# First block's neighbour attention: scores as 16 products per query tile, four heads by 32 queries in the weight columns, in place of 64

## The chip, the cores and the metric

One core of one Trainium2 chip runs the whole program. The metric is the device time of an execution in microseconds (us); lower is better. The engines are TensorE (PE; its weight loads have rows of their own, PEld), VectorE (DVE), ScalarE (ACT), GpSimd (POOL) and SyncE (SP), which here only issues transfers.

## What is computed

The input is one sequence of 2048 rows of width 128. Four blocks follow each other: an attention block "a", a feed-forward block with its own local attention, a grouped attention "b", and the feed-forward block again. The change touches one part of block "a", its window attention. There are 16 heads of width 8, and every query sees the 65 keys from 32 before it to 32 behind it:

```python
def _window_attention(q, k, v, rel_bias):
    qh = q.reshape(B, S, N_HEADS, HEAD_DIM).transpose(0, 2, 1, 3)
    ...
    def score_step(_, w):
        off = w - HALF
        ks = jax.lax.dynamic_slice_in_dim(kp, w, S, axis=2)
        s = jnp.einsum('bhsd,bhsd->bhs', qh, ks) * scale
        s = s + rel_bias[off + WINDOW][None, :, None]
        valid = (pos + off >= 0) & (pos + off < S)
        s = jnp.where(valid[None, None, :], s, -jnp.inf)
        return (None, s)
    ...
    attn = jax.nn.softmax(scores, axis=0)
```

Everything is float32.

## The kernel before, in words

The program is a row of phases, each a block in which every engine has its own written order of instructions and waits on semaphores; at a phase's end the engines meet. Block "a" has: two normalisations, the projections (`a_project_phase`), an addition, the window attention (`a_band_phase`, tiles `aw_...`), and the gate with the output projection (`a_gate_phase`, tiles `ag_...`).

The window attention goes over the sequence in 16 tiles t of 128 queries, and a tile has four blocks b of W = 32 queries; a block needs N = 96 keys (32 + 2 x 32). The 16 heads are cut into four quarters q: heads 4q to 4q+3 lie in SBUF partitions 32q to 32q+31. A product contracts over these 32 partitions; that only one of the four heads counts is reached with `g.qm`, which holds the queries four times, each copy i with three of every four heads set to zero (the ACT's `evacuate` in `a_project_phase`, L389). So a product with copy i of quarter q gives the scores of head 4q+i.

For one tile the steps are:

- `add` on DVE (L538), in two halves of eight heads: adds the bias of relative positions `g.relb`, which also carries the mask of the 96 keys down to the 65. For the first and last tile a second addition (L544) masks the keys outside the sequence with `g.edge`.
- `negate` on DVE (L553): the negated row maximum of each head, again in two halves.
- `exp` on ACT (L591): 16 activations of 128x96, in four quarters of four.
- `turn` on PE (L494): four transposes for each quarter into one of two banks of `aw_psT`; `keep` copies each to `aw_pts`, quarters 0 and 2 on ACT (L597), 1 and 3 on DVE (L559).
- `weigh` on PE (L506): 64 products of the transposed probabilities (32 weight columns) with the values and a column of ones (9 moving columns), 128 pairs in the profile.
- `norm` on DVE (L564, L567), `turn_out` on PE (L514), `finish` on ACT (L602).

`aw_psS` holds one tile only: `score(t+1)` waits until both additions of tile t are done. The orders by hand are, for step i:

```python
# PE:  turn_out(i-3), turn(i-1,2), turn(i-1,3), score(i+1), turn(i,0), turn(i,1), weigh(i-1)
# DVE: add(i,0), negate(i,0), keep(i-1,1), add(i,1), negate(i,1), keep(i-1,3), norm(i-2)
# ACT: exp(i-1,2), keep(i-1,0), exp(i-1,3), keep(i-1,2), exp(i,0), exp(i,1), finish(i-3)
```

SP moves the values into four shifted copies at the phase's start. The program of this phase is written out for all tiles, with no loop.

Of the kernel before, what the change touches and what calls it, by code (L numbers as in the profile page):

```python
# [15 lines left out]
ACT = mybir.ActivationFunctionType  # L16
ALU = mybir.AluOpType
AX = mybir.AxisListType

P = 128  # L20
D = 128
S = 2048
NT = S // P
BANK = 512
HALO_A, HALO_F = 32, 64
NEG = -1.0e30

A_HEADS, A_HD = 16, 8
F_HEADS, F_HD, F_INNER, F_DEPTH = 8, 64, 512, 2
HID = int(D * 4 * 2 / 3)  # L30
HID_CUTS = [(0, 128), (128, 128), (256, HID - 256)]
# [74 lines left out]
def bc(ap, axis, n):  # L106

    ap = ap.unsqueeze(axis)
    shape = list(ap.shape)
    shape[axis] = n  # L110
    return ap.broadcast_to(shape)
# [147 lines left out]
def a_project_phase(nc, g, hT, weights, ahead):  # L259
# [3 lines left out]
    with ExitStack() as ctx:  # L263
        m = Space(nc, ctx, "ap")
        w6, cols, rows = weights
# [111 lines left out]
        @block.scalar  # L377
        def _(act):
            act.wait_ge(shifted, 1)

            def exp(t, s):
                act.wait_ge(kneg_done, t + 1)
                wait(act, featured, t - 1)
                act.activation(kexp[:, s, :], kneg[:, s, :], ACT.Exp).then_inc(kexped, 1)

            def evacuate(c, s):
                act.wait_ge(q_done, 3 * c + 1)
                for i in range(4):
                    last = act.activation(g.qm[:, i, c * BANK:(c + 1) * BANK], psQ[:, 0, :], ACT.Identity,  # L389
                                          bias=shift[:, i:i + 1], scale=gain[:, i:i + 1])  # L390
                last.then_inc(q_evac, 1)
                act.wait_ge(q_done, 3 * c + 2)
                act.activation(g.klocT[:, HALO_A + c * BANK:HALO_A + (c + 1) * BANK], psQ[:, 1, :], ACT.Identity,
                               bias=cols[:, 1:2]).then_inc(q_evac, 1)
                act.wait_ge(q_done, 3 * c + 3)
                wait(act, q_kept, c - 1)
                act.activation(qb[:, s, :], psQ[:, 2, :], ACT.Identity, bias=cols[:, 2:3]).then_inc(q_evac, 1)

            def query_exp(c, s):
                act.wait_ge(qneg_done, c + 1)  # L400
                wait(act, q_kept, c - 1)
                act.activation(qexp[:, s, :], qneg[:, s, :], ACT.Exp).then_inc(qexped, 1)

            for i in range(NT):
                exp(i, i % 2)
                if i % 4 == 1:
                    evacuate(i // 4, (i // 4) % 2)
                if i % 4 == 3:
                    query_exp(i // 4, (i // 4) % 2)
# [19 lines left out]
        self.finished = sem("finished")  # L429

A_BLOCK = 32
A_SPAN = A_BLOCK + 2 * HALO_A

def a_band_phase(nc, g, k):
# [5 lines left out]
    with ExitStack() as ctx:  # L442
# [15 lines left out]
        def part(i):  # L458
            return slice(i * W, (i + 1) * W)
# [16 lines left out]
        @block.tensor  # L476
        def _(pe):
            def score(t):

                wait(pe, k.added, 2 * t)  # L480
                for i in range(4):
                    for b in range(4):
                        at = t * P + b * W
                        for q in range(4):
                            last = pe.matmul(psS[part(b), q, i * N:(i + 1) * N], g.qm[part(q), i, at:at + W],  # L485
                                             g.klocT[part(q), at:at + N], start=True, stop=True)
                last.then_inc(k.scored, 1)

            def turn(t, q):

                pe.wait_ge(k.exped, 4 * t + q + 1)
                wait(pe, (k.kept_act, k.kept_dve)[q % 2], 2 * t + q // 2)
                for j in range(4):
                    last = pe.transpose(psT[0:N, q % 2, j * P:(j + 1) * P], probs[:, t % 2, 4 * q + j, :], g.ident[:])  # L494
                last.then_inc(k.transposed, 1)

            def weigh(t):

                pe.wait_ge(k.kept_act, 2 * t + 2)
                pe.wait_ge(k.kept_dve, 2 * t + 2)  # L500
                wait(pe, k.normed, t)
                if t % 4 == 0:
                    pe.wait_ge(k.v_moved[t // 4], 80)
                for h in range(H):
                    for b in range(4):
                        last = pe.matmul(out3[part(b), h, :], pts[0:N, t % 2, h, part(b)], g.v4[0:N, b, t, h, :],  # L506
                                         start=True, stop=True)
                last.then_inc(k.weighed, 1)

            def turn_out(t):  # L510

                pe.wait_ge(k.normed, t + 1)
                wait(pe, k.finished, t)
                pe.transpose(psW[:, 0:P], on[:, t % 2, :], g.ident[:]).then_inc(k.turned, 1)  # L514

            score(0)
            for i in range(NT + 3):
                if 3 <= i:
                    turn_out(i - 3)
                if 1 <= i <= NT:  # L520
                    turn(i - 1, 2)
                    turn(i - 1, 3)
                if i + 1 < NT:
                    score(i + 1)
                if i < NT:
                    turn(i, 0)
                    turn(i, 1)
                if 1 <= i <= NT:
                    weigh(i - 1)

        @block.vector
        def _(dve):
            def add(t, half):

                cut = slice(8 * half, 8 * half + 8)
                dve.wait_ge(k.scored, t + 1)
                wait(dve, k.exped, 4 * (t - 2) + 2 * half + 2)
                ins = dve.tensor_tensor(biased[:, t % 2, cut].rearrange("p (q i) n -> p q (i n)", q=2),  # L538
                                        psS[:, 2 * half:2 * half + 2, 0:4 * N],
                                        g.relb[:, cut].rearrange("p (q i) n -> p q (i n)", q=2), ALU.add)  # L540
                ins.then_inc(k.added, 1)
                if t in (0, NT - 1):
                    dve.wait_ge(k.added, 2 * t + half + 1)
                    dve.tensor_tensor(biased[:, t % 2, cut], biased[:, t % 2, cut], bc(g.edge[:, min(t, 1), :], 1, 8), ALU.add)\  # L544
                       .then_inc(k.edged, 1)

            def negate(t, half):

# [183 lines left out]
def attention_a(nc, g, dram, tables):  # L732
    with ExitStack() as ctx:
# [2 lines left out]
        hT = m.sb("hT", [P, S])  # L736
        zn = m.sb("zn", [P, NT, D])
        g.v4 = m.sb("v4", [P, 4, NT, A_HEADS, A_HD + 1])
        g.qm = m.sb("qm", [P, 4, S])
        g.klocT = m.sb("klocT", [P, S + 2 * HALO_A])  # L740
        g.qlinT = m.sb("qlinT", [P, S])
        g.winT = m.sb("winT", [P, S])
        g.KV = m.sb("KV", [P, D])
        g.KS = m.sb("KS", [P, P])
        g.relb = m.sb("relb", [P, A_HEADS, A_SPAN])
        g.edge = m.sb("edge", [P, 2, A_SPAN])
        g.hmask = m.sb("hmask", [P, 4])
        ln = m.sb("ln", [P, 2])
        loaded, padded = m.sem("loaded"), m.sem("padded")
        with nc.Block() as block:  # L750
# [9 lines left out]
            def _(pool):  # L760
# [16 lines left out]
        wo = m.sb("wo", [P, D])  # L777
        gate_cols = m.sb("gate_cols", [P, 2])
        bo = m.sb("bo", [P, D])
        ahead = [(g.edge[:], dram["edge"]), (g.relb[:], dram["relb"]),  # L780
                 (wg1[:], dram["wg1"].rearrange("(c p) n -> p c n", p=P)), (wg2[:], dram["wg2"]), (wo[:], dram["wo"]),
                 (gate_cols[:, 0:1], dram["bg1"].unsqueeze(1)), (gate_cols[:, 1:2], dram["bg2"].unsqueeze(1)),
                 (bo[:], dram["bo"].partition_broadcast(P))]
# [1068 lines left out]
def constants():  # L1852

    f = np.float32
    half = np.arange(0, F_HD, 2, dtype=f)
    inv = (f(1.0) / np.power(f(10000.0), half / f(F_HD))).astype(f)
    t = np.arange(S, dtype=f)
    fr = (t[:, None] * inv[None, :]).astype(f)
    b = ((half + f(0.4 * F_HD)) / f(1.4 * F_HD)).astype(f)
    scale = np.power(b[None, :], ((t - S // 2) / f(32.0)).astype(f)[:, None]).astype(f)  # L1860
    cos, sin = np.cos(fr).astype(f), np.sin(fr).astype(f)
    tab = np.zeros((S, 4, F_HD), f)
    for j, sc in enumerate((scale, f(1.0) / scale)):
        gain = f((8.0, 1.0)[j])
        tab[:, j] = gain * np.concatenate([cos * sc, cos * sc], 1)
        tab[:, 2 + j] = gain * np.concatenate([-sin * sc, sin * sc], 1)
    r2, c2 = np.arange(P)[:, None] % HALO_F, np.arange(P)[None, :]
    band = np.where((c2 >= r2) & (c2 <= r2 + HALO_F), 0.0, NEG).astype(f)
    band0 = np.where((c2 >= HALO_F) | (np.arange(P)[:, None] >= HALO_F), band, f(NEG)).astype(f)
    edge = np.zeros((P, 2, A_SPAN), f)  # L1870
    edge[:A_BLOCK, 0, :HALO_A] = NEG
    edge[P - A_BLOCK:, 1, A_SPAN - HALO_A:] = NEG
    hmask = (np.arange(D)[:, None] // A_HD % 4 == np.arange(4)[None, :]).astype(f)
    return {"tables": tab, "bandmask": np.stack([band, band0], 1), "edge": edge, "hmask": hmask}

def band_of(rel_bias):

    r, c = np.arange(P)[:, None] % A_BLOCK, np.arange(A_SPAN)[None, :]
    inside = (c >= r) & (c <= r + 2 * HALO_A)  # L1880
    at = np.where(inside, c - r + HALO_A, 0)
    rows = rel_bias[at]
    return np.ascontiguousarray(np.where(inside[:, :, None], rows, np.float32(NEG)).transpose(0, 2, 1))

# [14 lines left out]
```

## Time and profile before

| | |
|---|---|
| median of 3 runs | 2562.07 us (2561.87 to 2562.1) |
| the profiled execution | 2559.6 us, its span 2557.8 us |
| window attention, in the profile | from 88.4 to 225.2 us of the span |
| PE, DVE, ACT busy over the span | 87%, 74%, 68% |
| PE, DVE, ACT busy in the window attention | 97.8, 91.25, 89.08 of 136.8 us |

The times in the rows are microseconds from the span's start. A row of the timeline merges neighbouring instructions of one kind, so "x50" are 50 instructions, and the number in square brackets is the time in which the engine was idle before them, with the work that ended it. "issue" there means that the engine waited for nothing that the profile shows. PEclk is the granted TensorE clock as a share of 2.4 GHz, 0.5 being 1.2 GHz.

### The profile page before, as it was taken

What the parts mean: (1) busy time and instruction counts of PE and PEld (TensorE: products, weight loads), DVE (VectorE), ACT (ScalarE), POOL (GpSimd) and SP (SyncE); (2) the same over time, 40 slices, a digit from 0 to 9 for tenths busy, and PEclk for the clock granted to TensorE, in tenths of its full rate; (3) what the DMA queues carried; (4) which work ended last, traced back from release to release, by engine and by line L of the source; (5) the groups of instructions that cost most, each with busy time, mean ns of one, the idle gap of its engine ahead of it and who ended that gap; (6) DMA issues with size and microseconds to landing.
All of it is one profiled execution on the core that took longest, in us unless ns stands there. A gap on an engine that the chain in (4) does not pass through costs nothing. (4 is left out here: it accounts for less than half of the span.)

```text
span 2557.8 us, 48888 instructions
## 1 busy us (share of the span) xinstructions
PE 2215.5 (87%) x18008; PEld 1184.0 (46%) x18008; DVE 1903.8 (74%) x2680; ACT 1729.8 (68%) x3665; POOL 1583.7 (62%) x994
## 2 busy tenths in 40 slices
PE   3677479887867999999999999999999957888797
PEld 1464247745763333333333333333333324675486
DVE  6767797687674777778878878778788649668775
ACT  3663388677752777777777777777777739777785
POOL 3000382274220999899889998899999969226622
PEclk9888799998986999999999999999999979899898
DMA  2100002001200000000000000000000010210021
GB/s 81 44 5 2 28 1 64 20 14 32 52 24 0 1 1 1 1 1 1 1 1 1 1 1 1 1 1 1 1 1 1 1 28 1 51 33 14 22 48 32
DMA packets 37699, 39.11 MB, mean 15 GB/s; under 512 B 14724, under 2 KB 26136, under 8 KB 37464
## 3 DMA queue, kind: packets, MB, share of 16 engines
q1 hardware_dynamic: 37464, 35.98, 5.7%
q8 instruction: 147, 2.41, 0.4%
q14 instruction: 88, 0.72, 0.1%
HBM read 15.52 MB, written 1.05 MB: 6 GB/s over the span
## 5 line engine op out<-in xcount | busy, mean ns | idle before, releaser
L1541 POOL TENSOR_TENSOR bh_acc<-bh_acc,bh_pt 128x1024 f32<-128x1024 f32 x448 | 1059.2, 2364 | 106.7 <-ACT bh_pt L1776 50.8
L1678 DVE TENSOR_REDUCE bh_mx<-bh_psM 128x2 f32<-128x1024 f32 x512 | 622.2, 1215 | 249.5 <-PE bh_psM L1574 249.5
L1776 ACT ACTIVATE bh_pt<-bh_psS 128x1024 f32<-128x1024 f32 x512 | 496.8, 1022 | 275.6 <-PE bh_psS L1589 274.8
L1601 PE MATMUL bh_psO<-bh_pt,bh_v 128*64 128x512 f32 x2048 | 495.7, 605 | 0.0
L1589 PE MATMUL bh_psS<-bh_qT,bh_kT 64*128 64x512 f32 x2048 | 484.2, 591 | 1.4 <-ACT bh_psS L1764 1.4
L1764 ACT COPY bh_psS<-bh_row 128x1024 f32<-128x1024 f32 x321 | 324.9, 1030 | 0.0
L1574 PE MATMUL bh_psM<-bh_kr,bh_qr 64*128 64x512 f32 x1024 | 268.1, 518 | 20.9 <-DVE bh_mx L1678 16.6
L1589 PEld LDWEIGHTS bh_psS<-bh_qT,bh_kT 64*128 64x128 f32 x2048 | 193.9, 186 | 142.2 <-issue 94.5
L1711 DVE COPY bh_psS<-bh_row 128x1024 f32<-128x1024 f32 x191 | 232.7, 1219 | 30.1 <-ACT bh_pt L1776 30.0
L1574 PEld LDWEIGHTS bh_psM<-bh_kr,bh_qr 64*128 64x128 f32 x1024 | 105.0, 186 | 307.1 <-issue 302.4
L1601 PEld LDWEIGHTS bh_psO<-bh_pt,bh_v 128*64 128x64 f32 x2048 | 124.2, 136 | 221.4 <-issue 203.1
L1690 DVE RECIPROCAL bh_psW<-bh_psW 128x128 f32<-128x128 f32 x128 | 121.5, 953 | 26.1 <-PE bh_psW L1612 26.1
L203 POOL TENSOR_SCALAR f0n_var<-f0n_var 128x4 f32<-128x4 f32 x4 | 1.5, 379 | 201.7 <-DVE f0n_var L188 201.7
L1537 POOL TENSOR_TENSOR bh_acc<-bh_pt 128x1024 f32<-128x1024 f32 x32 | 75.8, 2368 | 67.7 <-ACT bh_pt L1776 67.7
L591 ACT ACTIVATE aw_probs<-aw_biased,aw_nb 128x96 f32<-128x96 f32 x256 | 73.0, 365 | 10.8 <-DVE aw_nb L553 10.8
L1755 ACT COPY bh_row<-bh_psW 128x512 f32<-128x512 f32 x64 | 37.5, 586 | 56.9 <-PE bh_psW L1632 56.9
L1219 ACT ACTIVATE f00b_probs<-f00b_psS,f00b_nb,f_rn 128x128 f32<-128x128 f32 x128 | 56.6, 464 | 14.9 <-DVE f00b_nb L1165 14.9
L1219 ACT ACTIVATE f10b_probs<-f10b_psS,f10b_nb,f_rn 128x128 f32<-128x128 f32 x128 | 56.6, 464 | 14.8 <-DVE f10b_nb L1165 14.8
L1219 ACT ACTIVATE f11b_probs<-f11b_psS,f11b_nb,f_rn 128x128 f32<-128x128 f32 x128 | 56.6, 465 | 14.1 <-DVE f11b_nb L1165 14.1
L1219 ACT ACTIVATE f01b_probs<-f01b_psS,f01b_nb,f_rn 128x128 f32<-128x128 f32 x128 | 56.6, 464 | 13.2 <-DVE f01b_nb L1165 13.2
L1152 POOL TENSOR_TENSOR f11b_probs<-f11b_probs,f11b_rs 128x512 f32<-128x512 f32 x16 | 16.7, 1041 | 67.6 <-DVE f11b_rs L1173 67.6
L1152 POOL TENSOR_TENSOR f00b_probs<-f00b_probs,f00b_rs 128x512 f32<-128x512 f32 x16 | 16.7, 1041 | 66.8 <-DVE f00b_rs L1173 66.8
(463 smaller groups left out, 4353.2 us busy)
## 6 DMA issues: line engine op xcount, KB each, us to landing
f_wqkv<-in_wqkv SPq DMA_DIRECT2D x6, 768.0 KB, 4.2
f00b_vs<-f_V SPq DMA_DIRECT2D x32, 128.0 KB, 2.4
f01b_vs<-f_V SPq DMA_DIRECT2D x32, 128.0 KB, 2.4
f10b_vs<-f_V SPq DMA_DIRECT2D x32, 128.0 KB, 2.4
f11b_vs<-f_V SPq DMA_DIRECT2D x32, 128.0 KB, 2.4
g_tab<-in_tables SPq DMA_DIRECT2D x1, 2048.0 KB, 9.0
f_w<-in_w SPq DMA_DIRECT2D x4, 341.0 KB
a_v<-a_v SPq DMA_DIRECT2D x8, 144.0 KB, 2.7
```

Of the source, the lines that this page charges most:

```text
L591: last = act.activation(probs[:, t % 2, h, :], biased[:, t % 2, h, :], ACT.Exp, bias=nb[:, t % 2, h:h + 1])
L1219: last = act.activation(probs[:, u % 2, h, :], psS[:, u % 2, h % 2, h // 2 * P:(h // 2 + 1) * P], ACT.Exp, bias=nb[:, u % 2, h:h + 1], sca ...
L1537: pool.tensor_tensor(acc[:, j % 2], pt[:, (n - 1) % RING], pt[:, n % RING], ALU.add)\
L1541: pool.tensor_tensor(acc[:, j % 2], acc[:, j % 2], pt[:, n % RING], ALU.add).then_inc(k.summed, 1)
L1574: last = pe.matmul(psM[:, h, :], qr[half[h], j % 3, q * P:(q + 1) * P], kr[half[h], group(j) % 2, c * BANK:(c + 1) * BANK], start=True, st ...
L1589: last = pe.matmul(psS[:, 2 * (n % 2) + h, :], kT[half[h], group(j) % 2, kt * P:(kt + 1) * P], qT[half[h], j % 3, :], start=False, stop=Tr ...
L1601: last = pe.matmul(psO[half[h], :], v[:, kt, gr * B_HD:(gr + 1) * B_HD], pt[:, n % RING, h, :], start=kt == 0, stop=kt == KEYS - 1)
L1678: dve.tensor_reduce(mx[:, j % 2, q, :, c], psM[:], axis=AX.X, op=ALU.max).then_inc(k.topped, 1)
L1690: dve.reciprocal(psW[:, cut], psW[:, cut]).then_inc(k.inverted, 1)
L1711: dve.tensor_copy(psS[:, 2 * (n % 2):2 * (n % 2) + 2, :], row[:, j % 2]).then_inc(k.filled_dve, 1)
L1764: act.copy(psS[:, 2 * (n % 2):2 * (n % 2) + 2, :], row[:, j % 2]).then_inc(k.filled_act, 1)
L1776: act.activation(pt[:, n % RING], psS[:, 2 * (n % 2):2 * (n % 2) + 2, :], ACT.Exp).then_inc(k.exped, 1)
```

## The change

One product now takes all four copies i as its weight columns: 4 x 32 = 128 columns (head within the quarter, query), so one product for each b and q, 16 in a tile. Its output has head and query in the partitions, and the blocks b side by side in the free dimension. For this `g.qm` is laid out by blocks, and what follows uses index 4q+b where it had the head: the bias `g.relb` has a row for every (head, query) and four quarters in place of 16 heads, and is read four times over b; `weigh` takes its probabilities from partition columns of head h % 4. The masking of the keys outside the sequence becomes an in-place addition on the 2x32 columns that they are, and `g.edge` and its load are gone.

```diff
@@ a_project_phase, ACT
-                    last = act.activation(g.qm[:, i, c * BANK:(c + 1) * BANK], psQ[:, 0, :], ACT.Identity,
+                    last = act.activation(g.qm[:, c * BLOCKS_A:(c + 1) * BLOCKS_A, i, :],
+                                          psQ[:, 0, :].rearrange("p (k r) -> p k r", r=A_BLOCK), ACT.Identity,
                                           bias=shift[:, i:i + 1], scale=gain[:, i:i + 1])
@@ a_band_phase, PE
-                for i in range(4):
-                    for b in range(4):
-                        at = t * P + b * W
-                        for q in range(4):
-                            last = pe.matmul(psS[part(b), q, i * N:(i + 1) * N], g.qm[part(q), i, at:at + W],
-                                             g.klocT[part(q), at:at + N], start=True, stop=True)
+                for b in range(4):
+                    at = t * P + b * W
+                    for q in range(4):
+                        last = pe.matmul(psS[:, q, b * N:(b + 1) * N], g.qm[part(q), 4 * t + b].rearrange("p i r -> p (i r)"),
+                                         g.klocT[part(q), at:at + N], start=True, stop=True)
...
-                        last = pe.matmul(out3[part(b), h, :], pts[0:N, t % 2, h, part(b)], g.v4[0:N, b, t, h, :],
+                        last = pe.matmul(out3[part(b), h, :], pts[0:N, t % 2, h // 4 * 4 + b, part(h % 4)], g.v4[0:N, b, t, h, :],
@@ a_band_phase, DVE
-                ins = dve.tensor_tensor(biased[:, t % 2, cut].rearrange("p (q i) n -> p q (i n)", q=2),
-                                        psS[:, 2 * half:2 * half + 2, 0:4 * N],
-                                        g.relb[:, cut].rearrange("p (q i) n -> p q (i n)", q=2), ALU.add)
-                ins.then_inc(k.added, 1)
+                four = biased[:, t % 2, cut].rearrange("p (q b) n -> p q b n", q=2)
+                dve.tensor_tensor(four, psS[:, 2 * half:2 * half + 2, 0:4 * N].rearrange("p q (b n) -> p q b n", b=4),
+                                  bc(g.relb[:, 2 * half:2 * half + 2], 2, 4), ALU.add).then_inc(k.added, 1)
                 if t in (0, NT - 1):
                     dve.wait_ge(k.added, 2 * t + half + 1)
-                    dve.tensor_tensor(biased[:, t % 2, cut], biased[:, t % 2, cut], bc(g.edge[:, min(t, 1), :], 1, 8), ALU.add)\
-                       .then_inc(k.edged, 1)
+                    outside = four[:, :, 0, 0:HALO_A] if t == 0 else four[:, :, 3, N - HALO_A:N]
+                    dve.tensor_scalar(outside, outside, NEG, None, ALU.add).then_inc(k.edged, 1)
@@ attention_a
-        g.qm = m.sb("qm", [P, 4, S])
+        g.qm = m.sb("qm", [P, S // A_BLOCK, 4, A_BLOCK])
-        g.relb = m.sb("relb", [P, A_HEADS, A_SPAN])
-        g.edge = m.sb("edge", [P, 2, A_SPAN])
+        g.relb = m.sb("relb", [P, 4, A_SPAN])
-        ahead = [(g.edge[:], dram["edge"]), (g.relb[:], dram["relb"]),
+        ahead = [(g.relb[:], dram["relb"]),
```

The order of the steps stays. On PE, at the third step of the window attention (the names are as in the list above, the count is of products as the program writes them), it was:

```order
L485 MATMUL aw_psS<-a_klocT,a_qm 32x96 x64
L494 MATMUL aw_psT<-g_ident,aw_probs 96x128 x8
L506 MATMUL aw_psO<-a_v,aw_pts 32x9 x64
L514 MATMUL aw_psW<-g_ident,aw_on 128x128
L494 MATMUL aw_psT<-g_ident,aw_probs 96x128 x8
```

and is now:

```order
L486 MATMUL aw_psS<-a_klocT,a_qm 128x96 x16
L495 MATMUL aw_psT<-g_ident,aw_probs 96x128 x8
L507 MATMUL aw_psO<-a_v,aw_pts 32x9 x64
L515 MATMUL aw_psW<-g_ident,aw_on 128x128
L495 MATMUL aw_psT<-g_ident,aw_probs 96x128 x8
```

A quarter of the score products stands there, each with 128 output partitions in place of 32; the rest is as it was.

On DVE, at the first tile, where the keys before the sequence are masked, it was:

```order
L538 TENSOR_TENSOR aw_biased<-aw_psS,a_relb 128x768
L544 TENSOR_TENSOR aw_biased<-aw_biased,a_edge 128x768
L553 TENSOR_REDUCE aw_nb<-aw_biased 128x8
L538 TENSOR_TENSOR aw_biased<-aw_psS,a_relb 128x768
L544 TENSOR_TENSOR aw_biased<-aw_biased,a_edge 128x768
```

and is now:

```order
L540 TENSOR_TENSOR aw_biased<-aw_psS,a_relb 128x768
L545 TENSOR_SCALAR aw_biased<-aw_biased 128x2x32
L553 TENSOR_REDUCE aw_nb<-aw_biased 128x8
L540 TENSOR_TENSOR aw_biased<-aw_psS,a_relb 128x768
L545 TENSOR_SCALAR aw_biased<-aw_biased 128x2x32
```

The masking works on 64 elements of a partition in place of 768; the additions keep their size.

## Rows read from the trace of the kernel before

**Rows 1.** Busy time, instructions and clock by stretch: the window attention whole, below its header.

```profile
core 0: us, PE busy (x) PEld busy (x) DVE busy (x) ACT busy (x) POOL busy (x), PEclk, DMA share, GB/s
88.40:225.20 136.80, 97.80 (x4368) 80.07 (x4368) 91.25 (x132) 89.08 (x304) 0.00 (x0) 0.86 0.09 24
```

**Rows 2.** The same view: start, one tile, another at low clock, end.

```profile
88.40:102.70 14.30, 9.40 (x403) 7.54 (x404) 10.58 (x13) 7.84 (x28) 0.00 (x0) 0.66 0.69 182
...
117.60:125.10 7.50, 5.45 (x274) 4.52 (x275) 5.47 (x8) 5.72 (x21) 0.00 (x0) 1.00 0.03 8
...
142.50:150.30 7.80, 7.80 (x274) 6.64 (x275) 5.50 (x9) 4.49 (x16) 0.00 (x0) 0.57 0.02 4
...
208.40:225.20 16.80, 11.46 (x420) 9.14 (x419) 9.65 (x16) 8.96 (x31) 0.00 (x0) 0.77 0.02 4
```

**Rows 3.** Groups by line, 100 to 255 us: busy, mean ns, idle before, releaser.

```profile
L485 PE MATMUL aw_psS<-a_klocT,a_qm 32*32 32x96 f32 x1792 | 28.9, 275 | 11.6 <-issue 11.5
...
L538 DVE TENSOR_TENSOR aw_biased<-aw_psS,a_relb 128x768 f32<-128x768 f32 x29 | 27.6, 950 | 22.9 <-PE aw_psS L485 18.5 <-ACT aw_probs L591 4.4
L506 PE MATMUL aw_psO<-a_v,aw_pts 96*32 96x9 f32 x2048 | 23.9, 182 | 18.4 <-issue 17.0 <-DVE aw_on L567 1.4
```

**Rows 4.** Timeline of PE: start, us, operation, count, [idle before <-releaser].

```profile
100.75 1.75 PE L485 MATMUL aw_psS<-a_klocT,a_qm 32*32 32x96 f32 x128
...
109.36 0.84 PE L485 MATMUL aw_psS<-a_klocT,a_qm 32*32 32x96 f32 x50 [1.40 <-issue]
110.14 1.08 PE L494 MATMUL aw_psT<-g_ident,aw_probs 128*96 128x128 f32 x8
...
112.84 0.68 PE L506 MATMUL aw_psO<-a_v,aw_pts 96*32 96x9 f32 x60 [0.94 <-issue]
...
114.59 0.91 PE L485 MATMUL aw_psS<-a_klocT,a_qm 32*32 32x96 f32 x58
116.51 1.08 PE L485 MATMUL aw_psS<-a_klocT,a_qm 32*32 32x96 f32 x70 [1.01 <-issue]
...
222.30 1.25 PE L506 MATMUL aw_psO<-a_v,aw_pts 96*32 96x9 f32 x128 [1.36 <-DVE aw_on L567]
```

**Rows 5.** DMA queues, 88 to 212 us: packets, MB, share of 16 engines.

```profile
q8 instruction: 31, 0.51, 1.8%
```

**Rows 6.** Timeline of ACT and DVE in one tile.

```profile
179.26 0.58 ACT L597 COPY aw_pts<-aw_psT 96x512 f32<-96x512 f32 x1 [1.99 <-PE aw_psT L494]
179.74 2.23 ACT L591 ACTIVATE aw_probs<-aw_biased,aw_nb 128x96 f32<-128x96 f32 x8
181.88 0.24 ACT L602 COPY a_winT<-aw_psW 128x128 f32<-128x128 f32 x1
182.02 1.17 ACT L591 ACTIVATE aw_probs<-aw_biased,aw_nb 128x96 f32<-128x96 f32 x4
...
183.01 0.96 DVE L538 TENSOR_TENSOR aw_biased<-aw_psS,a_relb 128x768 f32<-128x768 f32 x1 [2.13 <-PE aw_psS L485]
```

**Rows 7.** The page, costliest groups: two row groups of the array at work.

```profile
L1589 PE MATMUL bh_psS<-bh_qT,bh_kT 64*128 64x512 f32 x2048 | 484.2, 591 | 1.4 <-ACT bh_psS L1764 1.4
```

**Rows 8.** Timeline of PE: products on the whole array, 128 weight columns.

```profile
500.37 1.49 PE L1299 MATMUL f00m_psU<-f00m_hnT,f_w 128*128 128x128 f32 x12
501.70 0.83 PE L1307 MATMUL f00m_psF<-f_w,f00m_ug 128*128 128x128 f32 x6
```

**Rows 9.** Timeline of PE: a score at the lower clock.

```profile
148.21 2.04 PE L485 MATMUL aw_psS<-a_klocT,a_qm 32*32 32x96 f32 x128
```

**Rows 10.** Timeline, a small DVE operation before the window attention, and its start.

```profile
63.65 0.23 DVE L345 TENSOR_SCALAR ap_kneg<-ap_kb 128x128 f32<-128x128 f32 x1
...
91.92 0.96 DVE L544 TENSOR_TENSOR aw_biased<-aw_biased,a_edge 128x768 f32<-128x768 f32 x1
...
94.86 2.39 PE L485 MATMUL aw_psS<-a_klocT,a_qm 32*32 32x96 f32 x128 [3.98 <-DVE aw_biased L538]
...
97.29 0.96 DVE L538 TENSOR_TENSOR aw_biased<-aw_psS,a_relb 128x768 f32<-128x768 f32 x1 [0.43 <-PE aw_psS L485]
```

More of the change, by code:

```diff
@@ L28 @@
 A_HEADS, A_HD = 16, 8
+A_BLOCK = 32
+A_SPAN = A_BLOCK + 2 * HALO_A
+BLOCKS_A = BANK // A_BLOCK
 F_HEADS, F_HD, F_INNER, F_DEPTH = 8, 64, 512, 2
@@ L429, in __init__ @@
         self.finished = sem("finished")
-A_BLOCK = 32
-A_SPAN = A_BLOCK + 2 * HALO_A
 def a_band_phase(nc, g, k):
@@ L1869, in constants @@
     band0 = np.where((c2 >= HALO_F) | (np.arange(P)[:, None] >= HALO_F), band, f(NEG)).astype(f)
-    edge = np.zeros((P, 2, A_SPAN), f)
-    edge[:A_BLOCK, 0, :HALO_A] = NEG
-    edge[P - A_BLOCK:, 1, A_SPAN - HALO_A:] = NEG
     hmask = (np.arange(D)[:, None] // A_HD % 4 == np.arange(4)[None, :]).astype(f)
-    return {"tables": tab, "bandmask": np.stack([band, band0], 1), "edge": edge, "hmask": hmask}
+    return {"tables": tab, "bandmask": np.stack([band, band0], 1), "hmask": hmask}
 def band_of(rel_bias):
@@ L1882, in band_of @@
     rows = rel_bias[at]
-    return np.ascontiguousarray(np.where(inside[:, :, None], rows, np.float32(NEG)).transpose(0, 2, 1))
+    rows = np.where(inside[:, :, None], rows, np.float32(NEG)).transpose(0, 2, 1)
+    heads = np.arange(P)[:, None] // A_BLOCK + 4 * np.arange(4)[None, :]
+    return np.ascontiguousarray(rows[np.arange(P)[:, None], heads])
 def kernel(**inputs):
```

## The prediction

> **What bounds the kernel now.** I look first at how long the window attention is and how busy its engines are in it. It takes 136.8 us of 2557.8, and no engine is busy for more than 97.8 of them [rows 1]. Nothing else in the program is edited, so this stretch is all there is to win. Cut at the first addition of each tile, it consists of a start of 14.3 us, thirteen tiles from 102.7 to 208.4 us, and an end of 16.8 us that holds the last tile and the drain [rows 2]. The thirteen take 105.7 / 13 = **8.13 us a tile**.
>
> Next, what one tile needs of each engine. DVE: 5.47 to 5.50 us busy, mostly in eight instructions [rows 2]. ACT, by the starts of its rows: a copy is followed after 179.74 - 179.26 = 0.48 us, eight activations take 181.88 - 179.74 = 2.14, the small copy 0.14 [rows 6]; a tile has 16 activations, two copies and one small copy, so 2 x 2.14 + 2 x 0.48 + 0.14 = 5.4 us. PE: about 5.45 us at the full clock [rows 2]. So each could do a tile in 5.5 us, and the tile takes 8.13. Both DVE and ACT wait for PE: DVE's first addition waited 2.13 us for the score, ACT's copy 1.99 us for the transposes [rows 6], and over the stage DVE's additions waited 18.5 us for scores [rows 3].
>
> And PE waits for nothing that shows: 11.5 us before score products and 17.0 before weighing ones are put down to "issue" [rows 3]. The timeline tells what this is. PE stops at 109.36, 112.84 and 116.51, in the middle of uniform work [rows 4]. From the first stop to the second it does 50 score pairs, 8 of transposes and the 128 - 60 = 68 weighing pairs ahead of the stop, 126 in all; from the second to the third 60, 2, 8 and 58, 128. A pair is two instructions, so the stop comes each 254 to 256 instructions, whatever they are. The restarts lie 3.48 and 3.67 us apart, though the work between takes only 2.6. Over the thirteen tiles 13 x 274 / 127 = 28.0 such blocks [rows 2] took 105.7 us, **3.77 us a block**. In the same stage an instruction queue moved 31 packets, 0.51 MB, so 16.5 KB each [rows 5]: one packet in 4 us. I read this as PE's instructions arriving in blocks of 16 KB, with one block under way at a time, and 274 / 127 x 3.77 = 8.13 us is what a tile costs for that reason. The Trainium skill ("Runtime: NRT & Kernel Launch", Instruction fetch mechanics) has blocks of 256 instructions too, which the trace bears out; it also calls the cost of a block's end mostly hidden, which the trace contradicts here.
>
> **The change part by part.** *Instructions.* The score goes from 128 pairs to 32, a tile from 274 to 178, so to 178 / 127 = 1.40 blocks, 1.40 x 3.77 = 5.28 us. The fetch falls from the sole bound to just under the 5.5 us of DVE and ACT.
>
> *The score itself.* At the full clock 128 pairs took 1.75 us [rows 4]. No row has a product of 32 rows by 128 weight columns. From below: on the whole array with 128 weight columns, twelve pairs of 128 moving columns take 501.70 - 500.37 = 1.33 us, 0.111 us each [rows 8]; with 96 moving columns and four row groups side by side that is at best 0.111 x 96 / 128 / 4 = 0.021 us, 0.67 for 32. From above: no overlap, and the transposes' 0.135 us a pair (1.08 / 8, rows 4), 4.3 us. I take 0.03 us a pair, **1.0 us**, because the nearest row, 64 rows by 128 weight columns in two row groups, has 484.2 us busy for 2048 products that last 591 ns each [rows 7]: 0.236 us each, so they overlap fully two by two; four row groups in turn (q is the inner loop) should too. This gives PE 5.45 - 0.75 = 4.7 us a tile, under the others.
>
> *The tile at the full clock.* The loops close at 5.5 us: on ACT the order is written so that turn(i-1,2) hides behind an exp, and score(i+1) (1.0 us) fits between turn(i-1,3) and the end of DVE's copy and norm (1.1 us). On top comes what is left of the fetch. The 128 weighing pairs run in 1.25 us [rows 4], the other 50 pairs would spread over the other 4.25. A block that holds almost only weighing pairs is used up in 1.3 us and waits 2.4 for the next; one that holds the 50 lasts over 4 us and waits for nothing. Averaged over all positions of a block's start, the wait is about 0.48 us, times 1.40 is 0.67 a tile; slack takes 0.1 of it. So **6.1 us**.
>
> *The tile at the lower clock.* A tile there was 7.80 us long, PE busy throughout, clock 0.57 [rows 2], its score 2.04 us [rows 9]. With a score of some 1.6 us the tile is 7.4. The stage's mean clock was 0.86 [rows 1], so 28% of the time was at 1.2 GHz. PE's idle share will be about what it was (4.7 of 6.1 against 5.45 of 7.5), so I keep the 28%: 0.72 x 6.1 + 0.28 x 7.4 = 6.46 us. Thirteen tiles: 13 x (8.13 - 6.46) = **21.7 us**.
>
> *Start.* It runs at the lower clock mostly (0.66, rows 2), and here the chain is plain: score(0), addition, masking, reduction, addition, then score(1) waits for it [rows 10]. Two scores of 2.39 us become some 1.5, 1.8 us less. The masking of 0.96 us [rows 10] becomes an operation on 64 elements a partition; below, the 0.23 us of a 128-element one [rows 10], above, the same 0.96. I take 0.23, and one of them lies ahead of score(1): 0.7. Together **2.5**.
>
> *End.* Two maskings, 1.4 us, ahead of the last exps, then a chain of exps, transposes and weighing that is unchanged: **1.5**.
>
> *Moved or free.* The additions keep 768 elements, with the bias read four times over; the nearest row is their own 950 ns [rows 3], and I cost it at nothing; should the copied reading cost 10%, that is 0.2 us a tile on a near-bound engine, 3 us in all. ACT's writing of the queries in runs of 32 costs nothing by the same argument; it lies in another phase, 16 instructions. The smaller load of the bias lies far ahead of its use. PE's instructions shrink by 16 x 96 x 2 = 3072, twelve blocks of 256, so the loops behind stay where they were in their blocks.
>
> Sum: 21.7 + 2.5 + 1.5 = 25.7. From the profiled execution, 2559.6 us, that is 2533.9; the median of the runs shown lies 2.5 us above that execution, so 2562.1 - 25.7 = **2536.4 us**.
>
> **The rivals.**
> A, *the engines' own cycle, 5.6 us a tile*: the waits fall into slack, or the clock stays up. For it: the fetch needs only 5.28. Against: weighing is bunched. 13 x 2.53 + 4 = 36.9: 2525.
> B, *the fetch and the clock keep biting, 7.2 us a tile*: long waits behind the weighing let the clock fall more often, as it fell in several tiles before. 13 x 0.93 + 3.5 = 15.6: 2546.5.
> C, *the row groups do not overlap, slower*. A pair then costs the transposes' 0.135 us, the score 4.3 at full clock and 8.6 at the lower. PE becomes the bound: 3.7 + 4.3 = 8.0 us at full clock, 5.76 + 8.6 = 14.4 at the lower (7.80 - 2.04 = 5.76, rows 2, 9). With even a fifth of the time there, 0.8 x 8.0 + 0.2 x 14.4 = 9.3, 13 x 1.15 = 15 more, and 5 at the ends: 2582. It decides from about 0.107 us a pair, where 0.8 x (3.7 + 32w) + 0.2 x (5.76 + 64w) = 8.13. Against it stand rows 7, for it that loads of weights, not products, could be what queues. The Trainium skill ("TensorE: Matmul & The Clock Gate", LDWEIGHTS) speaks against this change: a load's time goes by columns, so a 32x128 load takes as long as a 128x128 one, an estimate of 107 ns at its figure, 3.4 us for the 32 loads if they came one after another; its section on packing small matmuls lets loads overlap when their row groups differ, as here.
> D, *another cause behind the "issue" stops*: if they do not go with the number of instructions, only the score's 0.75 us a tile is won where it is on the path: 13 x 0.5 + 4 = 10: 2552. Against it is the even count of 127 pairs.
>
> **How the numbers follow.** Forecast 0.62; A 0.12; B 0.17; C 0.04; D 0.03; the last 0.02 is that a tile is held by something unseen and nothing changes. The forecast's own bounds are 2530 to 2542 (a tile of 6.0 to 6.9 us); the range reaches to A's point and to B's beyond, 2524 to 2549, and leaves out C, part of D, and edges of A and B. A measurement of this kernel can tell about 0.2%, 5.1 us, from no change. Faster by more: all but C, no change and a corner of D, 0.93; within: 0.03; slower: 0.04.
>
> **What would show it.** Right: 32 pairs a score, done in 0.9 to 1.2 us at full clock; "issue" waits fewer, still about 127 pairs apart, and mostly ahead of or inside weighing; the additions' waits for scores down from 18.5 us to a few; a stage of about 111 us; DVE's and ACT's busy time unchanged except for the four maskings; some 12 fewer instruction packets. Wrong: a score above 2 us (C), a stage with stops at other counts (D), DVE instructions longer than 950 ns, a mean clock well below 0.86, or later phases of another length.

## The result

| | median | runs |
|---|---|---|
| before | 2561.97 us | 4, 2559.44 to 2562.1 |
| the change | **2537.89 us** | 4, 2536.27 to 2541.89 |
| ratio | 0.9911 | 95% interval 0.9893 to 0.9928 |

24 us or 0.9% faster; 2536.4 had been predicted, with a range of 2524 to 2549. The profiled execution of the changed kernel took 2537.95 us with a span of 2536.2 us, 21.6 us less span than before. Lines of the changed kernel are numbered one or two higher on PE (score L486, transposes L495, weighing L507), and the first addition is L540.

Busy time by stretch of the changed kernel: the window attention whole, then its start, thirteen tiles in one, and its end, cut where [rows 1, 2] are cut.

```profile
core 0: us, PE busy (x) PEld busy (x) DVE busy (x) ACT busy (x) POOL busy (x), PEclk, DMA share, GB/s
88.30:204.60 116.30, 94.18 (x2832) 78.50 (x2833) 87.34 (x132) 87.81 (x304) 0.00 (x0) 0.79 0.10 26
...
88.30:100.60 12.30, 8.70 (x115) 7.35 (x116) 8.92 (x12) 7.22 (x25) 0.00 (x0) 0.61 0.73 191
100.60:186.70 86.10, 70.86 (x2300) 59.34 (x2299) 70.15 (x105) 71.42 (x250) 0.00 (x0) 0.88 0.03 7
186.70:204.60 17.90, 14.62 (x420) 11.81 (x421) 8.27 (x17) 9.18 (x31) 0.00 (x0) 0.50 0.01 3
```

The stage went from 136.8 to 116.3 us [rows 1], which is 20.5 of the 21.6; what lies ahead of it and behind it kept its length to within 1 us (88.4 and 2332.6 us before, 88.3 and 2331.6 now). By parts: start 14.3 to 12.3, thirteen tiles 105.7 to 86.1 (8.13 to **6.62 us a tile**), end 16.8 to 17.9. The busy time of DVE and ACT over the thirteen tiles is 70.15 and 71.42, so 5.4 and 5.5 a tile, as before. PE does 2300 pairs in place of 3549, 96 fewer a tile, and runs 24% of this stretch at the lower clock (0.88).

Groups by line over the stage show where the idle time went (busy, mean ns of one, idle before it, releaser). The first row is the addition of the kernel before over its own stage, 88.4 to 225.2 us, because [rows 3] leave out the first 12 us; the others are of the change.

```profile
L538 DVE TENSOR_TENSOR aw_biased<-aw_psS,a_relb 128x768 f32<-128x768 f32 x32 | 30.4, 951 | 26.0 <-PE aw_psS L485 21.6 <-ACT aw_probs L591 4.4
...
L540 DVE TENSOR_TENSOR aw_biased<-aw_psS,a_relb 128x768 f32<-128x768 f32 x32 | 30.4, 949 | 7.4 <-PE aw_psS L486 7.4
L486 PE MATMUL aw_psS<-a_klocT,a_qm 32*128 32x96 f32 x512 | 25.3, 337 | 8.8 <-PEq L248 4.4 <-DVE aw_biased L540 3.2 <-issue 0.8
L507 PE MATMUL aw_psO<-a_v,aw_pts 96*32 96x9 f32 x2048 | 23.4, 184 | 11.6 <-issue 10.3 <-DVE aw_on L567 1.4
```

"issue" ahead of scores fell from 11.5 us to 0.8 and ahead of weighing from 17.0 to 10.3 [rows 3]; the additions' wait for scores fell from 21.6 to 7.4 over the whole stage. An addition costs 949 ns against 951: the bias read four times over is free.

Now the tiles one by one, in the same view.

```profile
129.10:134.50 5.40, 5.06 (x178) 4.17 (x178) 5.27 (x8) 5.40 (x20) 0.00 (x0) 1.00 0.01 3
134.50:142.70 8.20, 6.25 (x179) 5.43 (x179) 5.50 (x10) 5.60 (x21) 0.00 (x0) 0.79 0.02 4
142.70:148.10 5.40, 5.09 (x181) 4.10 (x179) 5.30 (x9) 5.40 (x20) 0.00 (x0) 1.00 0.01 3
```

Tiles of 5.4 us, in the two shown with ACT busy all the time, stand beside tiles of 8.2. The timeline of PE has the reason.

```profile
104.76 0.33 PE L507 MATMUL aw_psO<-a_v,aw_pts 96*32 96x9 f32 x9 [1.98 <-issue]
105.03 1.94 PE L495 MATMUL aw_psT<-g_ident,aw_probs 128*96 128x128 f32 x8
106.90 2.04 PE L486 MATMUL aw_psS<-a_klocT,a_qm 32*128 32x96 f32 x32
...
119.78 1.02 PE L486 MATMUL aw_psS<-a_klocT,a_qm 32*128 32x96 f32 x26 [0.21 <-issue]
...
134.38 1.08 PE L495 MATMUL aw_psT<-g_ident,aw_probs 128*96 128x128 f32 x8
135.38 1.16 PE L507 MATMUL aw_psO<-a_v,aw_pts 96*32 96x9 f32 x116
138.49 0.30 PE L507 MATMUL aw_psO<-a_v,aw_pts 96*32 96x9 f32 x12 [1.95 <-issue]
138.72 0.44 PE L515 MATMUL aw_psW<-g_ident,aw_on 128*128 128x128 f32 x1
138.96 1.91 PE L495 MATMUL aw_psT<-g_ident,aw_probs 128*96 128x128 f32 x8
140.80 1.79 PE L486 MATMUL aw_psS<-a_klocT,a_qm 32*128 32x96 f32 x32
...
146.16 1.15 PE L486 MATMUL aw_psS<-a_klocT,a_qm 32*128 32x96 f32 x32
```

Three of the stops: 1.98 us at 104.76, 0.21 at 119.78, 1.95 at 138.49, the last one twelve pairs before the end of a weighing. From the first to the second there are 377 pairs, and 377 again from the next one, at 124.80, to 138.49: three times 125.7, the distance of before the change (126 and 127 in [rows 4]). The two block ends in between cost little: the slower scores and transposes had filled the time, and the dearest of these ends, inside the score at 132.70, made it 1.74 us in place of 1.15. Behind the stops at 104.76 and 138.49 the transposes take 1.94 and 1.91 us in place of 1.08 and the score 2.04 and 1.79 in place of 1.15: the lower clock.

At the full clock the score is 1.15 us for 32 pairs, against 1.75 for 128 [rows 4]; wholly at the lower clock it is 2.04, against 2.39 for 128 [rows 10]. The 2.04 us of [rows 9] were only half at the lower clock, as the granted clock over the two old scores shows:

```profile
94.86:97.25 2.39, 2.39 (x129) 1.95 (x130) 1.89 (x2) 1.70 (x8) 0.00 (x0) 0.50 0.70 184
148.21:150.25 2.04, 2.04 (x130) 1.75 (x130) 1.14 (x3) 2.04 (x10) 0.00 (x0) 0.74 0.00 0
```

The instruction queue over the whole stage (packets, MB, share of 16 engines), before and then after:

```profile
q8 instruction: 34, 0.56, 1.8%
```

```profile
q8 instruction: 22, 0.36, 1.3%
```

Twelve packets of 16 KB fewer, as many as 16 x 192 = 3072 instructions are blocks of 256. The counts fit one by one: 4368 pairs are 34.1 blocks and moved 34 packets, 2832 pairs are 22.1 blocks and moved 22. The times fit too. Between 122 and 123 us this queue moved one packet of the 22,

```profile
q8 instruction: 1, 0.02, 7.9%
```

which began at 122.12; the stop of 2.11 us ended at 124.80, 2.7 us later. The trace shows the same at all eight stops of over 0.2 us in this stage: each ends 2.2 to 2.8 us after the start of a packet. In the kernel before, a packet started 1.1 to 1.4 us after the first restarts (106.74 after 105.33, 110.49 after 109.36), which makes up the 3.77 us a block. But 3.77 is a mean of that order and no constant: the block that began at 119.78 got its packet 2.3 us in, and the next block was there only after 5.0. Why the packet starts later there stays open.

### The profile page after: what moved, and what is told of

It reads as the page before. It is cut to its first block and busy times, and to the rows that moved or that the text cites. A ratio compares the mean times of both kernels' runs of the same rounds, so it can differ in the third digit from the quotient of the medians.

```text
span 2536.2 us, 45815 instructions
## 1 busy us (share of the span) xinstructions
PE 2210.1 (87%) x16472; PEld 1181.4 (47%) x16472; DVE 1899.9 (75%) x2680; ACT 1728.5 (68%) x3665; POOL 1583.9 (62%) x994
## 5 line engine op out<-in xcount | busy, mean ns | idle before, releaser
L1573 PE MATMUL bh_psM<-bh_kr,bh_qr 64*128 64x512 f32 x1024 | 268.1, 518 | 20.9 <-DVE bh_mx L1677 16.5
L1151 POOL TENSOR_TENSOR f10b_probs<-f10b_probs,f10b_rs 128x512 f32<-128x512 f32 x16 | 16.7, 1041 | 66.8 <-DVE f10b_rs L1172 66.8
```

The source lines that it names most:

```text
L1573: last = pe.matmul(psM[:, h, :], qr[half[h], j % 3, q * P:(q + 1) * P], kr[half[h], group(j) % 2, c * BANK:(c + 1) * BANK], start=True, st ...
```

## The experiments

In all of them a "tile" is the mean over the thirteen tiles between the first addition of tile 2 and that of tile 15. Two theories stood: F, PE's instructions arrive in blocks of about 127 pairs, one every 3.77 us where PE waits for each; W, what was won is PE's own work on the scores.

### Count put back: 48 tiny products behind each score

```diff
                         last = pe.matmul(psS[:, q, b * N:(b + 1) * N], ...
+                for b in range(4):
+                    for q in range(4):
+                        for j in range(3):
+                            last = pe.matmul(psS[part(j), q, 4 * N:4 * N + 1], g.qm[part(q), 4 * t + b, j],
+                                             g.klocT[part(q), t * P:t * P + 1], start=True, stop=True)
```

> The changed kernel with 48 more products behind each score (32 weight columns, one moving column, into unused columns of the score's banks): a tile is back at 274 pairs, with about 96 x 10 ns = 1.0 us more work of PE. Theory F (the instructions arrive in blocks, 3.77 us each): the tile goes back to 8.0 to 8.3 us, the stops come after every 127 pairs, the total to 2555 to 2563. Theory W (what was won is PE's work on the scores; the stops have another cause): the tile is 6.6 + at most 1.0 = 7.6 us, the total 2551 or less.

Measured: 2567.28 us (2564.66 to 2571.99), 1.0025 of before (interval 1.0015 to 1.0035). Its busy time by stretch, thirteen tiles:

```profile
104.10:213.90 109.80, 91.11 (x3550) 80.00 (x3551) 71.20 (x105) 71.55 (x245) 0.00 (x0) 0.77 0.02 4
```

```profile
119.77 1.00 PE L491 MATMUL aw_psS<-a_klocT,a_qm 32*32 32x1 f32 x96
120.70 1.08 PE L500 MATMUL aw_psT<-g_ident,aw_probs 128*96 128x128 f32 x8
121.71 0.59 PE L512 MATMUL aw_psO<-a_v,aw_pts 96*32 96x9 f32 x49
123.52 1.25 PE L512 MATMUL aw_psO<-a_v,aw_pts 96*32 96x9 f32 x79 [1.22 <-issue]
```

The tile is 109.8 / 13 = 8.44 us, above F's 8.0 to 8.3, and the total is above F's 2555 to 2563; W's 7.6 and 2551 are much further away. The 96 pairs took 1.00 us, as assumed, so with 1.0 us of work and 96 pairs the tile grew by 1.8. The excess over 8.13 goes with a clock of 0.77 against 0.90 before; that this is its whole cause was not tested.

### Work put back without the count: 4 full products behind each score

```diff
+                for q in range(4):
+                    last = pe.matmul(psS[:, q, 4 * N:4 * N + P], g.ident[:], g.klocT[:, 0:P], start=True, stop=True)
```

> The changed kernel with 4 more products behind each score, 128 weight columns and 128 moving columns on the whole array, into unused columns: 8 pairs, 8 x 0.111 = 0.9 us of PE's work at the full clock, almost no instructions. Theory F: the tile grows by 8 / 127 x 3.77 = 0.24 us and at most a little of the work, 6.7 to 7.1 us, total 2538 to 2545. Theory W: 6.6 + 0.9 = 7.5 us, total 2550.

Measured: 2544.08 us (2540.14 to 2547.55), 0.9929 of before (0.9914 to 0.9944). Start, thirteen tiles and end, and the added products:

```profile
88.30:104.80 16.50, 12.36 (x134) 10.88 (x131) 9.04 (x12) 8.19 (x29) 0.00 (x0) 0.65 0.61 160
104.80:190.30 85.50, 76.26 (x2406) 66.40 (x2405) 70.32 (x104) 71.42 (x247) 0.00 (x0) 0.96 0.02 4
190.30:206.65 16.35, 11.37 (x420) 9.08 (x419) 8.14 (x16) 8.87 (x30) 0.00 (x0) 0.76 0.02 5
```

```profile
115.57 1.16 PE L489 MATMUL aw_psS<-a_klocT,g_ident 128*128 128x128 f32 x8
```

A tile of 6.58 us, no longer than the change's 6.62, with about the same 1.0 us more for PE that the run before had. In this execution the count costs 1.8 us a tile and the work nothing. It was the fastest of the four, though: the median is 6.2 us above the change's, and if all of that fell on the tiles it would be 0.5 us for each, still under W's 0.9 (and 2544 under its 2550). So F stands, and W falls as the main cause; that the work is wholly free is not shown. The clock was 0.96 here, against 0.88, so some of the added work may have been paid by fewer stretches at 1.2 GHz. Between the two profiled executions it is 2.2 us of span, with a start of 16.5 us in place of 12.3 and an end of 16.35 in place of 17.9. Its stage moved 23 instruction packets; 2960 pairs are 23.1 blocks.

### The order of the score's products

```diff
-                for b in range(4):
-                    at = t * P + b * W
-                    for q in range(4):
+                for q in range(4):
+                    for b in range(4):
+                        at = t * P + b * W
```

> The changed kernel with q as the outer loop of the score and b as the inner: four products in a row lie in one row group. If the overlap of the row groups makes the score short, it goes from 1.15 us at the full clock to about 32 x 0.111 = 3.6 us, the tile to 7.5 to 8.5 us, total 2552 to 2565. If the array overlaps whatever the order, 1.15 us and 2538 stay.

Measured: 2564.56 us in a single run. PE in two tiles and the busy time over thirteen:

```profile
112.46 4.92 PE L486 MATMUL aw_psS<-a_klocT,a_qm 32*128 32x96 f32 x32
...
122.13 2.71 PE L486 MATMUL aw_psS<-a_klocT,a_qm 32*128 32x96 f32 x32
```

```profile
107.00:211.00 104.00, 101.27 (x2301) 90.95 (x2302) 70.59 (x105) 72.45 (x248) 0.00 (x0) 0.75 0.01 3
```

With four products in a row in one row group the same 32 pairs take 2.71 us in place of 1.15 at the full clock and 4.92 at the lower one; PE is busy for 101.27 of 104 us and is the bound, 8.00 us a tile. The whole gain is gone, with the same instructions. So rival C was real and one loop order away: its price came out at 2.71 / 32 = 0.085 us a pair, not 0.135, but half of these tiles' time was at the lower clock (0.75), where C had reckoned with a fifth. The Trainium skill ("TensorE: Matmul & The Clock Gate", Part 3, on packing small matmuls) says that weight loads overlap products in flight only when their row groups differ; the two orders, 1.15 and 2.71 us, agree.

### The weighing spread

```diff
-                if 1 <= i <= NT:
-                    turn(i - 1, 2)
-                    turn(i - 1, 3)
+                for q in (2, 3):
+                    if 1 <= i <= NT:
+                        turn(i - 1, q)
+                    if 2 <= i <= NT + 1:
+                        weigh(i - 2, q)
                 if i + 1 < NT:
                     score(i + 1)
-                if i < NT:
-                    turn(i, 0)
-                    turn(i, 1)
-                if 1 <= i <= NT:
-                    weigh(i - 1)
+                for q in (0, 1):
+                    if i < NT:
+                        turn(i, q)
+                    if 1 <= i <= NT:
+                        weigh(i - 1, q)
```

`weigh(t, q)` does the four heads of quarter q and waits for its own copy only; the first quarter waits for norm, the last one tells of the end.

> The changed kernel with each weighing cut into four quarters of 32 pairs that stand between the quarters of transposes, the last two in the next step: same instructions, spread evenly. Theory F in its simple form (a block is ready 3.77 us after the one before, so only bunched pairs wait): a block now lasts 127 / 178 x 5.5 = 3.9 us, the stops almost vanish, the tile is 5.5 to 5.9 us, the total 2524 to 2531. Rival: each block costs a fixed stop of about 2 us wherever it ends, so 6.5 us and 2537 stay; or the waits that the new order adds (PE behind DVE's norm ahead of each weighing) eat the gain, and waits for DVE show in place of the stops.

Measured: **2524.1 us** (2522.47 to 2524.44), 0.985 of before (0.9836 to 0.9865). The thirteen tiles, and a piece of PE:

```profile
100.50:171.70 71.20, 67.83 (x2302) 53.69 (x2301) 69.18 (x105) 70.17 (x247) 0.00 (x0) 1.00 0.03 7
```

```profile
118.77 0.60 PE L495 MATMUL aw_psT<-g_ident,aw_probs 128*96 128x128 f32 x4
119.30 0.37 PE L507 MATMUL aw_psO<-a_v,aw_pts 96*32 96x9 f32 x23
120.18 0.26 PE L507 MATMUL aw_psO<-a_v,aw_pts 96*32 96x9 f32 x9 [0.51 <-issue]
120.37 0.64 PE L495 MATMUL aw_psT<-g_ident,aw_probs 128*96 128x128 f32 x4
```

The tile is 5.48 us: DVE is busy for 69.18 and ACT for 70.17 of 71.2 us, so this is their bound. What is left of the stops is some half a microsecond. The granted clock is 1.00 through all thirteen tiles against 0.88 in the change. The same instructions in another order bring 13.8 us more, over half of what the change brought, and F in its simple form, a block ready 3.77 us after the one before, foretold the total and 5.5 us a tile, though that form is not exact, as the block of 5.0 us above shows. It beats both kernels and is the best version of this study.

### The weighing spread, but 64 score products

The same edit of the order in the kernel before.

> The kernel before, 64 score products, with only its weighing spread as in the run before this one. Theory F: 274 pairs a tile are 2.16 blocks, 8.1 us at 3.77 us each, and spreading has nothing to win, since all blocks wait already: tile 7.9 to 8.3 us, total 2556 to 2564. Rival (the order alone is what won, fewer products were not needed): PE's 5.45 us fit a tile of 5.5 to 6.0 us, total 2525 to 2533.

Measured: 2561.65 us (2559.05 to 2564.96), 0.9996 of before (0.9987 to 1.0006).

```profile
101.80:205.60 103.80, 82.25 (x3549) 63.47 (x3548) 70.78 (x105) 73.32 (x251) 0.00 (x0) 0.93 0.02 5
205.60:223.90 18.30, 13.09 (x420) 9.99 (x420) 9.66 (x16) 8.51 (x28) 0.00 (x0) 0.66 0.02 4
```

7.98 us a tile: with 28 blocks in thirteen tiles it is 103.8 / 28 = 3.7 us a block whatever the order. Fewer instructions are needed first, then the order pays.

### The weighing as 16 products

```diff
-                for h in range(H):
+                for h in range(0, H, 4):
                     for b in range(4):
-                        last = pe.matmul(out3[part(b), h, :], pts[0:N, t % 2, h // 4 * 4 + b, part(h % 4)], g.v4[0:N, b, t, h, :],
+                        last = pe.matmul(out3[:, h + b, :], pts[0:N, t % 2, h + b, :], g.v4[0:N, b, t, h, :],
```

> The changed kernel with 16 weighing products in place of 64: each takes all 128 columns of the transposed probabilities and the values of one head only, so three heads of four are weighed with the wrong values. A tile has 178 - 96 = 82 pairs, 0.65 of a block. Theory F: no stops, the tile at the 5.5 us of DVE and ACT, total about 2538 - 13 x 1.1 = 2524; the clock low more often, since PE needs only some 3.5 us a tile. Rival (something other than instruction blocks holds tiles of 8 us among those of 5.4): such tiles stay and the mean is 6.2 or more.

Measured: 2584.74 us in a single run; the expectation was wrong. The kernel leaves out the right values for three heads of four, and serves for its time alone. The thirteen tiles, and a weighing:

```profile
100.30:222.00 121.70, 121.58 (x1052) 113.34 (x1051) 71.02 (x105) 71.52 (x249) 0.00 (x0) 0.68 0.01 4
```

```profile
120.37 3.88 PE L507 MATMUL aw_psO<-a_v,aw_pts 96*128 96x9 f32 x32
```

No stop is left, as F says of 82 pairs, and the stage moved 10 packets where 1296 pairs are 10.1 blocks; but PE is busy for 121.58 of 121.7 us, so a stop would not be expected by any theory, and the rival of this run is not tested by it. Thirty-two pairs with nine moving columns take 3.88 us, 0.12 us each at a clock of 0.94, where 128 pairs with 32 weight columns took 1.25. I had priced a product by its moving columns. My reading, not tested by itself, is that these 96-row products leave no other row group to overlap with, and that the 128 weight columns then set the pace. The Trainium skill ("TensorE: Matmul & The Clock Gate", LDWEIGHTS) says that a load's time goes by its columns, not its rows; the 0.12 us are close to the 107 ns of its figure, while the 0.085 us a pair of the 32-row products in one row group lie below it. Gathering heads into the weight columns pays for the scores because their 32 rows leave four row groups to take in turn.

### The masking alone

```diff
-                    dve.tensor_tensor(biased[:, t % 2, cut], biased[:, t % 2, cut], bc(g.edge[:, min(t, 1), :], 1, 8), ALU.add)\
-                       .then_inc(k.edged, 1)
+                    outside = biased[0:W, 0, cut, 0:HALO_A] if t == 0 else biased[P - W:P, 1, cut, N - HALO_A:N]
+                    dve.tensor_scalar(outside, outside, NEG, None, ALU.add).then_inc(k.edged, 1)
```

> The kernel before with only the masking of the keys outside the sequence cut from 768 elements of a partition to 8 x 32, on the 32 partitions that need it. By the prediction's terms 0.7 us are won at the start and 1.4 at the end, 2 us of the total. Rival: the last tile's chain is held by ACT and PE, so that the end (16.8 us before) stays within 0.5 us, and only the start shows 0.7.

Measured: 2561.97 us in a single run, before 2562.78 us on the same chip. Start and end by stretch, and the masking:

```profile
88.30:101.80 13.50, 9.69 (x401) 7.84 (x402) 9.21 (x13) 7.76 (x27) 0.00 (x0) 0.65 0.67 174
...
208.00:225.70 17.70, 12.30 (x420) 9.90 (x421) 8.41 (x16) 8.74 (x30) 0.00 (x0) 0.67 0.02 4
```

```profile
91.73 0.28 DVE L545 TENSOR_SCALAR aw_biased<-aw_biased 32x256 f32<-32x256 f32 x1
```

0.96 us became 0.28, and the start 14.3 became 13.5: the 0.7 of the prediction is there. The end became longer, 17.7 against 16.8, and there the 1.4 us are not to be seen. Why not shows in the last tile, first of the kernel before, then of this run:

```profile
213.15 0.58 ACT L597 COPY aw_pts<-aw_psT 96x512 f32<-96x512 f32 x1 [2.54 <-PE aw_psT L494]
```

```profile
221.91 1.90 PE L506 MATMUL aw_psO<-a_v,aw_pts 96*32 96x9 f32 x128 [1.36 <-DVE aw_on L567]
```

ACT's exps of the last tile start behind a copy that waits for PE's transposes, and not for the masked scores. From the last tile's first addition to the last weighing both kernels take the same 13.92 us (208.38 to 222.30, 207.99 to 221.91): the maskings are off the path, as the rival said. The weighing and what follows take 3.8 us in place of 3.0, mostly because the weighing is at the lower clock, 1.90 us in place of 1.25 [rows 4].

## Why the prediction was right, and where it was not

- **The bound.** Right, and shown from both sides: the count alone brings the old time back, the work alone does not.
- **Small readings.** turn_out is one pair, so a tile had 273 pairs (4368 / 16) and has 177, and the distances between the first stops are 126 and 127 pairs; the working changes by less than 1%. In C the deciding price comes out at 0.105 us a pair, not 0.107.
- **The score at the full clock**, 1.0 us foretold, 1.15 measured; the row groups overlap, as [rows 7] suggested.
- **The tile at the lower clock** was mis-sized. The score there takes 2.04 us with 32 pairs; I had put 1.6. I had also read the 2.04 us of [rows 9] as a score at the lower clock, where only half of it was; wholly at the lower clock 128 pairs took 2.39. The change wins 0.35 us on a score at 1.2 GHz, and 0.6 at the full clock.
- **The tile**, 6.46 foretold, 6.62 measured. The waits that the working averaged to 0.6 us a tile exist as some 2 us in about every second or third tile and next to nothing in the others (5.4 us). The marked stops add up to 12.1 us over the thirteen tiles, 0.93 each: this term was too small, since a block can be longer in coming than 3.77 us. I had charged the clock with 28% of the time, from the whole stage; over the thirteen tiles it was 20% before (0.90) and 24% after (0.88). These errors partly cancel: 21.7 us foretold, 105.7 - 86.1 = 19.6 measured.
- **The start**: 2.5 foretold, 2.0 measured, but not of the terms that I had put. The two scores at the lower clock, 2.38 and 2.39 us, became 2.04 each, 0.7 us less together and not 1.8; the masking gave its 0.75; the rest is the third score, which runs at the full clock (1.75 to 1.15) and which I had left out.
- **The end**: 1.5 us shorter foretold, 1.1 longer measured. This step failed: the two maskings were taken to lie ahead of the last exps, and they do not. From the last tile's first addition to the last weighing it took 13.92 us before, 13.92 with the small maskings alone and 14.09 in the change. What follows took 3.0, 3.8 and 3.8 us, by the clock of the last weighing:

```profile
200.82 1.89 PE L507 MATMUL aw_psO<-a_v,aw_pts 96*32 96x9 f32 x128 [1.36 <-DVE aw_on L567]
```

In the change the copy ahead of the exps no longer waits behind a stop but behind transposes and weighing at the lower clock (0.50 over the whole end, 0.77 before), so nothing is won there either. In the other runs the end is 16.3 to 18.6 us, and 29 in the one with 16 weighing products.
- **The rivals.** A (5.6 us a tile) is what the spread order reached; it was out of the change's reach for the bunching named there. B, 7.2 us a tile, lies above the 6.62 measured, and with 24% in place of 20% at the lower clock there is little of its mechanism. C is refuted for this loop order and confirmed for the other. D is refuted by the two runs with count and work, and by the packets.
- The sum, 25.7, against 24.1 between the medians: start, tiles and end give 20.5 of the 21.6 us between the two spans; 1.1 lie outside the stage, and the rest is the scatter of runs (5.6 us within the change's four). In the stage the terms were 5.2 us too high together, so that the forecast lies only 1.5 us from the median is in part luck.
- **Its own signs.** The score, the stops' distance, the fewer packets and the unchanged DVE and ACT came as said. The stage is 116.3 us and not about 111, and its mean clock of 0.79 against 0.86, which I had named as a sign of being wrong, comes in large part from the end at 0.50.

## What to carry to other kernels

When an engine's idle time is put down to "issue", count its instructions between two stops: an even count means that the instructions themselves are late, and then the thing to save is their number, not their work. Once the number fits, spread the cheap ones evenly between the dear ones. More weight columns in one product are free only while the products of neighbouring instructions lie in different row groups.

## What the runs showed of the hardware that I had not expected

- Both stops of about 2 us on PE that are shown for the change were followed by the lower clock (transposes 1.94 and 1.91 in place of 1.08 us), while 13 tiles without long stops ran at 1.00. So a stop can be paid a second time in the work behind it. Not each one is: in the run with 4 full products a stop of 2.22 us had transposes at the full clock behind it.

```profile
162.60 0.30 PE L517 MATMUL aw_psW<-g_ident,aw_on 128*128 128x128 f32 x1 [2.22 <-issue]
162.74 1.04 PE L497 MATMUL aw_psT<-g_ident,aw_probs 128*96 128x128 f32 x8
```

- Over the nine traces, PE's 112 stops of 0.15 us or more behind 100 us in this stage end 2.1 to 3.1 us after the start of a packet of the instruction queue, and the stage moves one packet for each 128 pairs of straight-line code.
- At 1.2 GHz a 32x128 load and its 96 moving columns take 2.04 / 32 = 0.064 us a pair with four row groups in turn, 4.92 / 32 = 0.154 with one; at 2.4 GHz 1.15 / 32 = 0.036 and 0.085. So the lower clock costs nearly its full factor of two here, while 128 pairs of 32 columns took 1.75 and 2.39 us [rows 4, 10].
- 96 pairs of 32 weight columns and a single moving column take 1.00 us, 0.0104 us a pair, the same as with nine moving columns (1.25 / 128 = 0.0098): going from nine moving columns to one won nothing.
